# Graph network on one core: two matmul series made with 64 output partitions each in place of 128

**Trace summary.** How to read it: one execution, slowest core, us unless ns; L and a number is a source line. 1 busy time by engine, 2 the same in 40 slices (tenths; PEclk the granted TensorE clock), 3 DMA queues, 4 the chain that set the end, 5 groups by cost and what they waited for, 6 DMA issues and landing times.

```text
span 10999.4 us, 128950 instructions
## 1 busy us (share of the span) xinstructions
PE 7626.4 (69%) x43650; PEld 5068.7 (46%) x43651; DVE 5328.4 (48%) x7510; ACT 1161.4 (11%) x1852; POOL 5128.1 (47%) x5411
## 2 busy tenths in 40 slices
PE   4541787777665777776577777667777676777666
PEld 1111344555553455555445555544555553545554
DVE  5441346555443655544365544446554444655444
ACT  0000230111111011111101110110111011001001
POOL 6546105444543545544355444435444443554443
PEclk7775578777765887776688776668777776877776
DMA  3001573333331333333233333323333332333332
GB/s 97 19 18 27 129 198 81 75 80 81 79 78 45 84 82 79 82 81 78 50 83 83 81 77 80 76 51 81 81 78 79 80 77 54 82 83 84 85 81 67
DMA packets 726671, 848.86 MB, mean 77 GB/s; under 512 B 332864, under 2 KB 491856, under 8 KB 724976
## 3 DMA queue, kind: packets, MB, share of 16 engines
q1 hardware_dynamic: 542960, 649.79, 21.8%
q0 software_dynamic: 172288, 175.83, 8.3%
q10 hardware_dynamic: 10752, 14.69, 0.4%
HBM read 727.96 MB, written 111.79 MB: 76 GB/s over the span
## 4 chain that ended last, share of the span: by engine, by line
PE 45%; issue 22%; another core or an unknown queue 19%; DVE 10%; DVEq 2%; ACT 1%; DMA 1%; ACTq 0%; SPq 0%
PE bank L895 11%; PE bank L941 9%; PE bank L953 8%; PE bank L891 6%; PE bank L931 3%; PE bank L791 2%; DVE arena L1510 1%; DVE arena L1502 1%; PE bank L777 1%; DVE arena L1579 1%; PE bank L837 1%; PE bank L827 1%; DVEq L1602 1%; PE bank L812 1%
## 5 line engine op out<-in xcount | busy, mean ns | idle before, releaser
L732 POOL DMA_INDIRECT arena<-h_rows,src x4695 | 4484.5, 955 | 5357.6 <-DMA src<-src_tiles 3450.6
L895 PE MATMUL bank<-w2s,arena 128*128 128x128 f32 x9200 | 1784.5, 362 | 1120.9 <-DVE arena L1584 462.7
L895 PEld LDWEIGHTS bank<-w2s,arena 128*128 128x128 f32 x9200 | 1592.5, 264 | 1380.6 <-issue 748.7
L953 PEld LDWEIGHTS bank<-arena 112*128 112x128 f32 x8960 | 1353.1, 228 | 1073.5 <-issue 1043.7
L953 PE MATMUL bank<-arena 112*128 112x64 f32 x8960 | 1456.9, 314 | 542.2 <-issue 518.7
L1584 DVE TENSOR_TENSOR arena<-arena,bank 128x512 f32<-128x512 f32 x560 | 384.9, 687 | 1798.0 <-remote 1030.8
L1116 ACT ACTIVATE arena<-bank,tenth 128x512 f32<-128x512 f32 x590 | 405.0, 687 | 6891.1 <-PE bank L891 3303.0
L941 PE MATMUL bank<-arena 128*64 128x496 f32 (+7 forms) x4480 | 811.8, 444 | 259.2 <-issue 253.1
L891 PE MATMUL bank<-nodes_state,edge_w 64*128 64x512 f32 x1180 | 792.6, 743 | 198.0 <-issue 188.6
L941 PE MATMUL bank<-x_packed,arena 128*64 128x496 f32 (+7 forms) x4480 | 768.1, 437 | 213.9 <-issue 210.8
L1558 DVE TENSOR_TENSOR nodes_state<-nodes_state,bank 64x80 f32 x1180 | 274.2, 232 | 1244.4 <-remote 1087.5
(11 more groups left out here) (173 smaller groups left out, 5873.4 us busy)
## 6 DMA issues: line engine op xcount, KB each, us to landing
arena<-slot_pick SPq DMA_DIRECT2D x560, 448.0 KB
arena<-h_rows SPq DMA_DIRECT2D x560, 224.0 KB
nodes_state<-attr_t SPq DMA_DIRECT2D x590, 128.0 KB
arena<-h_rows,src POOLq DMA_INDIRECT x4695
x_packed<-slot_attr SPq DMA_DIRECT2D x560, 128.0 KB
slot_pick<-arena SPq DMA_DIRECT2D x112, 448.0 KB, 3.3
slots<-arena SPq DMA_DIRECT2D x8, 1904.0 KB, 14.3
arena<-slots SPq DMA_DIRECT2D x112, 136.0 KB
```

The source lines that it names most:

```text
L732: pool.indirect_dma_start(to[0:n, at:at + D], None, table, bass.IndirectOffsetOnAxis(ap=index[0:n, t:t + 1], axis=0)).then_inc(landed(t), 16)
L895: mm = pe.matmul(to[:, j * P:(j + 1) * P], acts[:, j * TILE:(j + 1) * TILE], w2s[:, :], start=True, stop=True)
L953: mm = pe.matmul(slot_ps[:, at:at + D], source_pick[0:ROWS, i % 2, k * TILE:(k + 1) * TILE], source_rows[0:ROWS, i % 2, k * D:(k + 1) * D] ...
```

**Old kernel.**

| | before |
|---|---|
| median of 3 runs | 10976.58 us (10963.79 to 10989.01) |
| the profiled execution, its own time | 11001.38 us |
| its span in the profile | 10999.4 us |
| mean granted TensorE clock, share of full | 0.731 |
| TensorE matmul busy | 7626.4 us (69%), 43650 instructions |
| TensorE weight load busy | 5068.7 us (46%), 43651 instructions |
| VectorE / GpSimd / ScalarE busy | 48% / 47% / 11% |
| instructions in all | 128950 |

**Computes.**

```python
h = jnp.maximum(_layernorm(x, axis=-1), 0.0)      # input of the first round
for l in range(5):
    h = _leaky(x @ W1[l] + b1[l]) @ W2[l] + b2[l]
    e = _leaky(edge_attr @ We1[l] + be1[l]) @ We2[l] + be2[l]
    msg = h[src] * e * dot_scale[l]
    agg = jax.ops.segment_sum(msg, dst, num_segments=n)
    out = x + agg * res_w[l]
    mu = jnp.mean(out, axis=-1, keepdims=True)
    var = jnp.mean(jnp.square(out - mu), axis=-1, keepdims=True)
    x = (out - mu) * jax.lax.rsqrt(var + LN_EPS) * ln_g[l] + ln_b[l]
```

**Patch.** In the slot row matmuls and in the second edge layer the stationary operand of 128 columns is used in two halves of 64 columns. Each half writes its 64 of the 128 output partitions, with the same moving operand. The last two matmuls of a series each raise the semaphore by one, so the waits on it count in twos.

```diff
-            def edge_out(acts, to):
+            def edge_out(acts, to, done):
                 for j in range(TPH):
-                    mm = pe.matmul(to[:, j * P:(j + 1) * P], acts[:, j * TILE:(j + 1) * TILE],
-                                   w2s[:, :], start=True, stop=True)
-                return mm
+                    for half in range(2):
+                        at = j * TILE + half * D
+                        mm = pe.matmul(to[half * D:(half + 1) * D, j * P:(j + 1) * P], acts[:, at:at + D],
+                                       w2s[:, :], start=True, stop=True)
+                        if j == TPH - 1:
+                            mm.then_inc(done, 1)
...
-                        mm = pe.matmul(slot_ps[:, at:at + D], source_pick[0:ROWS, i % 2, k * TILE:(k + 1) * TILE],
-                                       source_rows[0:ROWS, i % 2, k * D:(k + 1) * D], start=True, stop=True)
-                    mm.then_inc(source_ready, 1)
+                        for half in range(2):
+                            slot = k * TILE + half * D
+                            mm = pe.matmul(slot_ps[half * D:(half + 1) * D, at:at + D],
+                                           source_pick[0:ROWS, i % 2, slot:slot + D],
+                                           source_rows[0:ROWS, i % 2, k * D:(k + 1) * D], start=True, stop=True)
+                            if k == TPG - 1:
+                                mm.then_inc(source_ready, 1)
...
-                        edge_out(hidden[:, 0, k % 2, :], e_ps).then_inc(e_ready, 1)
+                        edge_out(hidden[:, 0, k % 2, :], e_ps, e_ready)
...
-                        edge_out(hidden[:, 1, k % 2, :], slot_ps).then_inc(slot_e_ready, 1)
+                        edge_out(hidden[:, 1, k % 2, :], slot_ps, slot_e_ready)
...
-                        dve.wait_ge(source_ready, l * NB + i + 1)
+                        dve.wait_ge(source_ready, 2 * (l * NB + i + 1))
...
-                        dve.wait_ge(e_ready, l * GA + k + 1)
+                        dve.wait_ge(e_ready, 2 * (l * GA + k + 1))
...
-                        dve.wait_ge(slot_e_ready, l * NB + k + 1)
+                        dve.wait_ge(slot_e_ready, 2 * (l * NB + k + 1))
```

More of the change, by code:

```diff
@@ L628, in step @@
                     if 0 <= i + 1 < NB:
-                        sp.wait_ge(source_ready, l * NB + i + 2)
+                        sp.wait_ge(source_ready, 2 * (l * NB + i + 2))
                         ahead(load_source_pick, i + 3, NB)
@@ L904, in far_pass @@
                     pe.wait_ge(far_hid_acted, n + 1)
-                    edge_out(hidden[:, 0, 0, :], e_ps).then_inc(far_e_ready, 1)
+                    edge_out(hidden[:, 0, 0, :], e_ps, far_e_ready)
                     with pe.Fori(0, FW) as w:
@@ L1518, in far_pass @@
                     edge_leaky(0, hidden[:, 0, 0, :]).then_inc(far_hid_acted, 1)
-                    dve.wait_ge(far_e_ready, n + 1)
+                    dve.wait_ge(far_e_ready, 2 * (n + 1))
                     edge_biased(e_ps[:, :], e_ps[:, :]).then_inc(far_e_biased, 1)
```

**Predicted.** The prediction took TensorE to bound the edge stage for much of the time. About 300 us gained by shorter matmuls against 630 us for fetching added code made net plus 330 us: 11,310 us, range 10,750 to 11,900 us.

**Effect.** New time over old: 1.0464, so slower.

In ten runs of each the changed kernel took 11462.82 us (11399.57 to 11491.72), the kernel before 10949.79 us (10860.21 to 10989.01): ratio 1.0464, 95% interval 1.0432 to 1.0495. The prediction of 11,310 us, slower by over 0.2% with a chance of 0.68, has the side right and holds the time in its range. Its reason did not hold.

What follows compares the result with a forecast made beforehand.

Steps and rivals of the forecast that it cites:

- The gain from shorter matmuls: Edge stage on TensorE: split slot row matmuls save likelier 270 us, the second edge layer some 40 us, about 300 us in all.
- The cost of the added code: Instruction queue q8: 36,300 added instructions need about 146 more packets at 6.5 us each; two thirds counted, 630 us.
- issue time: TensorE's chain: 2,420 us, 22%, waiting for nothing the profile shows; pauses inside unbroken runs taken as lacking fetched instructions.
- The price of 630 us: Fetching added code on q8: two thirds of the 950 us that 146 more packets would cost if all issue time were fetch.
- The strongest case for the other side: Pauses come from data traffic or existing waits, fetching costs nothing more, shorter matmuls give 300 us: 10,680 us; chance of faster 0.27.

**Why the prediction was right on the time and wrong on the cause.**

**The main cause of the measured outcome.** The change makes TensorE's work shorter and loses 4.6% because TensorE sits idle longer while GpSimd's indirect gathers hold its signals back. With the eight indirect gathers of a group replaced by plain loads of as many bytes, the unsplit kernel took 7121.62 us and the split one 6833.92 us: the split gains 288 us. With the gathers it went from 10949.79 to 11462.82 us. While a run of indirect gathers lasts, TensorE's semaphores rise up to several microseconds late, until 1 to 3 us after the run's end. Some signal was held for 4,604 us of the kernel before and 4,862 us of the changed one, and for 27 us without indirect gathers. TensorE's idle time within that grew from 2,091 to 3,070 us, its busy time fell by 519 us, and the rest of its idle time grew by 48 us: together the 508 us by which the profiled execution is longer. The clock is part of the price of a pause: it was granted at 0.731 and 0.721 of full speed with the gathers, and at 0.864 and 0.861 with plain loads.

**Why the split makes TensorE idle longer there is not shown.** A step has 100 matmul instructions with the split and 68 without, and in a run of eight gathers (10.1 us) the median that started was 62 and 58. That suggests a limit by number. Three kernels with 16 more matmul instructions in a step than the kernel before speak against number alone. TensorE's idle time in a run of eight, 3.4 us in the kernel before (median), was 5.8 us with the slot rows alone split, 3.4 us with the second layer alone split and 1.1 us with one-column matmuls added. The lateness of the slot rows' signal, 6.1 us after the change and 1.0 us before (medians), isn't needed for the loss either. With SyncE's loads reordered in both kernels it was 0.05 us in the split one, which still took 5.4% longer than the unsplit one.

**The gain from shorter matmuls: right in the sum partly by luck.** The prediction put at most 1.54 us for 32 slot row instructions where 16 had taken 2.00 us, and 2.15 us against 2.22 us for the second layer. Both were measured without stalls at the full clock: 1.15 us against 2.00 us, and 1.97 us against 2.02 us. The 2.22 us added two overlapping halves of 1.11 us. The prediction expected 300 us in all, and with plain loads 288 us were measured. But there TensorE's busy time fell by 621 us and its idle time rose by 322 us, so the prediction had the shortening too small and left out that part of it only turns into waiting. The page "TensorE: Matmul & The Clock Gate" of the Trainium skill, in "Why this matters for your kernels", says that outputs on different partition slices land in distinct column groups and can run concurrently. The trace agrees: the two halves of the slot rows started 6 to 7 ns apart.

**The cost of the added code: the step that failed.** The prediction took the pauses inside unbroken series to be TensorE running out of fetched instructions, at 6.5 us a packet. The packets came as counted, 142 more against 146. But with plain loads the split kernel brought the same 142 packets more and was 288 us faster. The page "Runtime: NRT & Kernel Launch" of the Trainium skill, "Instruction fetch mechanics", says that the sequencer fetches the next 16 KiB block while it executes the current one, so that crossing a block is mostly hidden. The trace agrees: the packets are of 16,384 bytes, and no cost of them is seen. The issue time priced there is mostly the stall: of the chain's issue time, 1,509 of 2,389 us before and 3,062 of 4,596 us after lie where some signal was held.

**Why the number came out near all the same.** The price of 630 us was two thirds of all "issue" time scaled by the added code. Issue time was mostly the stall, and the stall took more from the split kernel too, so the scaled number came near for another reason: luck. What the split cost beside its gain is an estimated 513 + 288 = 800 us, against 630 us, if the 288 us are the gain in both settings. That isn't sure: at the lower clock the slot rows went from 3.67 to 1.97 us, twice the gain of the full clock.

**The strongest case for the other side was partly right.** It said that the pauses come from data traffic, that fetching costs nothing more, and that the shorter matmuls then give 300 us. No run shows a cost of fetching, and the pauses do come with a kind of data movement. But they grew with the split, and that took more than the gain.

**What stays open.** Either half of the split alone lost 4.0% (slot rows) or 3.3% (second layer), and both together 4.6%; why they don't add was not found. With the second layer alone split, TensorE's idle time within the holds was 2,210 us, hardly more than the 2,091 us of the kernel before, and its busy time 7,753 us against 7,626 us; where the rest of its loss lies wasn't followed. Putting SyncE's load of source indices ahead of its wait for the slot rows changed nothing (1.0025, with the split 1.056). Letting GpSimd wait after every fourth gather took the unsplit kernel to 9172.27 us, 15.6% less, and the split one to 9636.55 us, so the split still lost 5.1%. The one run that added matmuls without a split (1.0474) also added 2.7 us of execution to a step, so its time says nothing of the loss by number. Which part of an indirect gather holds TensorE up wasn't tried: it may be the making of its descriptors, its scattered reads, or the length of GpSimd's work. Plain loads change all of these: GpSimd was busy with them for 2,483 us in place of 4,485 us.

**What to carry to other kernels.**

Where a semaphore's waiters go on microseconds after the matmul's end in the profile, look at what GpSimd does at that time, and not at the matmul; busy and "issue" shares don't show it. Beside long series of indirect gathers, a wait inside the series can be worth far more (15.6% here) than the change to the matmuls (4.6% lost). Here a matmul split in two column halves was faster by itself with 64 moving columns (2.00 to 1.15 us) and hardly with 128 (2.02 to 1.97 us), and it doubles the instructions: try it with the neighbours that the kernel really has.

**What the runs showed of the hardware.**

- Indirect gathers from GpSimd hold back TensorE's semaphores: late by a median of 6.1 us for the slot rows in the changed kernel, by at most some 50 ns with plain loads on the same queue (q0, 172,288 packets in both).
- The kernel before fell from 10847.82 to 7121.62 us with the gathers replaced: 3,726 us hung on them, though the profile puts no wait of TensorE down to a gather. Part of it is the clock, granted at 0.731 with the gathers and at 0.864 without.
- In the step shown TensorE started five matmul instructions between 3900.7 and 3905.9 us and none until 3908.08 us. The granted clock was 1.00 up to 3905.9 us and 0.50 to 0.51 from there to 3912.8 us.
- Matmuls of 64 output partitions set between ones of 128 don't overlap them: eight pairs took 4.73 us, and the eight wide ones alone 2.00 us, while halves alone took 1.15 us for the same result.
